# Mask bytes read as 8-bit floats, layer 1 folded inside the first chunk, and weight splits placed in the first and last pair

## The edit

The mask bytes stay bytes: they are laid out with 8 planes x 16 rows on the partitions and read by TensorE as 8-bit floats against a small bf16 matrix that holds the bits' powers, so that one product sums the planes; each product fills 32 columns of the array and 32 partitions of the result, four of them side by side. These sums are placed ahead of the S4 kernel's matmuls. GpSimd's elementwise work of the opening goes to VectorE. The fold into M1 and BW is placed between the steps of chunk 0's layer 0. The splits of Wc, Wqk, A2, Wf, Bm and the adapter rows move into the first pair, and the layer 3 weight is built in the last pair, without the trip through DRAM. Toeplitz rows 0 and 1 of a chunk are loaded ahead of its x, and x comes in four parts.

```diff
--- before.py
+++ after.py
...
-        planes = mid(0, 32, u8).rearrange("p (i s k n) -> p i s k n", i=KD, s=2, k=8)
-
-        halves = [BGF[:, 0:4 * D], stage[2].rearrange("p k n -> p (k n)"),
-                  stage[3].rearrange("p k n -> p (k n)")] + [
-                      w[:, :, :, :].rearrange("p s k n -> p (s k n)").bitcast(fp32) for w in (M1, Wqk, Wc)] + [
-                          mid(0, 8), mid(8, 8)]
-        planes16 = [a.bitcast(bf16).rearrange("p (k n) -> p k n", k=8) for a in halves]
+        planes = mid(0, 32, u8).rearrange("p (s g n) -> p s g n", s=2, g=32)
...
+        WEIGHTS = ((Wrf[:, :, :], A1W[:, :, :, 128:AW]), (a1s, A1W[:, :, :, 0:128]), (stage[1], Wc), (stage[0], Wqk),
+                   (a2s, A2), (stage[2], Wf), (bms, Bm))
...
             def load_x(c, first=False):
 
-                if not first:
-                    sp.wait_ge(sem["x1_ready"], c * KD)
-                sp.dma_start(xTc[:, :, :], xT.rearrange(kp, p=128)[:, :, bass.ds(c * TOK, TOK)]
-                             ).then_inc(sem["x_loaded"], 16)
-
-            def load_toeplitz(c, first=False):
-                for j in range(NJ):
+                for k in range(KD):
+                    if not first:
+                        sp.wait_ge(sem["x1_ready"], (c - 1) * KD + (k + 1))
+                    sp.dma_start(xTc[:, k, :], xT[128 * k:128 * k + 128, bass.ds(c * TOK, TOK)]
+                                 ).then_inc(sem["x_loaded"][k], 16)
+
+            def load_toeplitz(c, pairs, first=False):
+                for j in pairs:
...
+            for i in range(2):
+                half = slice(16 * i, 16 * i + 16)
+                sp.dma_start(planes[:, 0, half], masks_p[:, half]).then_inc(sem["masks"][i], 16)
+                sp.dma_start(planes[:, 1, half], masks_n[:, half]).then_inc(sem["masks"][i], 16)
             sp.dma_start(w1n, w1.rearrange(kp, p=128)).then_inc(ld["w1"], 16)
-            sp.dma_start(planes[:, :, 0], masks_p).then_inc(ld["masks"], 16)
-            sp.dma_start(planes[:, :, 1], masks_n).then_inc(ld["masks"], 16)
+            sp.dma_start(wcn, Wc1.rearrange(kp, p=128)).then_inc(ld["wcn"], 16)
...
-            load_toeplitz(0, first=True)
-
+            load_toeplitz(0, (0, 1), first=True)
             sp.wait_ge(sem["wq_tr"], KD)
             sp.dma_start(stage[0], WqkT.rearrange(kp, p=128)).then_inc(ld["wqk"], 16)
+            load_toeplitz(0, (2, 3), first=True)
             sp.wait_ge(sem["wq_tr"], 2 * KD)
-            sp.dma_start(stage[1], W3T.rearrange(kp, p=128)).then_inc(ld["w3t"], 16)
-            sp.wait_ge(sem["sw_ps"], 1)
+            sp.dma_start(stage[1], WcT.rearrange(kp, p=128)).then_inc(ld["wc"], 16)
+            sp.wait_ge(sem["m1_ps"], KD)
             sp.dma_start(bms, BmT).then_inc(ld["bm"], 16)
-            sp.wait_ge(sem["ag_ps"], 16)
-            sp.dma_start(la3, loraA).then_inc(ld["la3"], 16)
-            sp.dma_start(lb3, loraBT).then_inc(ld["lb3"], 16)
-            sp.wait_ge(sem["w2_ps"], 2)
-            sp.dma_start(wcn, Wc1.rearrange(kp, p=128)).then_inc(ld["wcn"], 16)
-            sp.wait_ge(sem["numbers_a"], 7)
-            sp.dma_start(wcs, WcT.rearrange(kp, p=128)).then_inc(ld["wc"], 16)
-            sp.wait_ge(sem["w2_ps"], KD)
-            sp.dma_start(a2s, A2T.rearrange(kp, p=128)).then_inc(ld["a2"], 16)
-            sp.wait_ge(sem["m1_ps"], KD + 1)
+            sp.wait_ge(sem["bw_ps"], 1)
             sp.dma_start(stage[2], W2fT.rearrange(kp, p=128)).then_inc(ld["wf"], 16)
 
-            sp.wait_ge(sem["w3_hi"], KD)
-            sp.wait_ge(sem["w3_lo"], KD)
-            sp.dma_start(w3d.rearrange("p (s k n) -> p s k n", s=NP, k=KD), W3s).then_inc(sem["w3_saved"], 16)
-            load_x(1)
-            load_toeplitz(1)
-            with sp.Fori(2, NCH) as c:
+            with sp.Fori(1, NCH) as c:
+                load_toeplitz(c, (0, 1))
                 load_x(c)
-                load_toeplitz(c)
-
-            sp.wait_ge(sem["q2_tr"], NCH * NJ)
-            sp.wait_ge(sem["w3_saved"], 16)
-            sp.dma_start(W3, w3d.rearrange("p (s k n) -> p s k n", s=NP, k=KD)).then_inc(ld["w3f"], 16)
+                load_toeplitz(c, (2, 3))
+
+            sp.wait_ge(sem["gelu_ready"], NCH * NJ)
+            sp.dma_start(lb3[:, :], loraBT).then_inc(ld["lb3"], 16)
+            sp.dma_start(la3[:, :], loraA).then_inc(ld["la3"], 16)
+            sp.wait_ge(sem["g2_ready"], NCH * KD)
+            for i in range(2):
+                sp.dma_start(w3s[i], W3T.rearrange(kp, p=128)[:, 2 * i:2 * i + 2]).then_inc(sem["w3t"][i], 16)
...
-            pl.wait_ge(ld["cst"], 16)
-            pl.wait_ge(sem["kargs"], 1)
-            G.tensor_tensor(MAG, bc(aa, [128, T, 64], 2), bc(cst[:, C_M:C_M + 64], [128, T, 64], 1),
-                            ALU.mult).then_inc(sem["mag_ready"], 1)
-
-            pl.wait_ge(sem["as_hi"], 1)
-            G.tensor_tensor(asn16[:, 1], asn, asn16[:, 0], ALU.subtract).then_inc(sem["as_lo"], 1)
-
-            pl.wait_ge(ld["masks"], 32)
-            pl.wait_ge(sem["big_args"], 1)
-            G.tensor_copy(planes16[0], planes[:, 0, 0]).then_inc(sem["numbers_p"], 1)
...
             pl.wait_ge(sem["idx_ready"], 2)
-            pl.wait_ge(sem["numbers_a"], 5)
-            for g in range(4):
+            pl.wait_ge(sem["w2_ps"], KD)
+            for g in range(HC):
                 pl.indirect_dma_start(bgs[:, g], None, Bs, bass.IndirectOffsetOnAxis(ap=bidx[:, g:g + 1], axis=0)
                                       ).then_inc(sem["bg_gathered"], 16)
-            biases_of(0)
-            for g in range(4, HC):
-                pl.wait_ge(sem["bg_lo"], g - 3)
-                pl.indirect_dma_start(bgs[:, g % 4], None, Bs, bass.IndirectOffsetOnAxis(ap=bidx[:, g:g + 1], axis=0)
-                                      ).then_inc(sem["bg_gathered"], 16)
-
-            pl.wait_ge(sem["wf_hi"], 1)
-            G.tensor_tensor(Wf[:, 1], stage[2], Wf[:, 0], ALU.subtract).then_inc(sem["wf_lo"], 1)
...
-            def numbers(i, s):
-
-                A(planes16[2 * i + s], planes[:, i, s], Cp).then_inc(sem["numbers_a"], 1)
...
-            for m in range(4, 10):
+            for m in range(4, 16):
                 adapters(m)
-            act.wait_ge(ld["masks"], 32)
-            numbers(1, 0), numbers(0, 1)
-            adapters(10), adapters(11), adapters(12), adapters(13)
+            act.wait_ge(sem["w2_bits"], 1)
+            for i in range(KD):
+                act.wait_ge(sem["w2_ps"], i + 1)
+                A(W2T[:, i, :], ZB[i][:, :], Cp, scale=rscl).then_inc(sem["w2_ready"], 1)
...
+            def split_hi(n):
+                full, split = WEIGHTS[n]
+                act.wait_ge(ARRIVED[n], 16)
+                A(split[:, 0], full, Cp, scale=SW).then_inc(sem["w_hi"], 1)
+
+            def m1_hi(k):
+                act.wait_ge(sem["m1_ps"], k + 1)
+                A(M1[:, 0, k, :], ZB[k][:, :], Cp, scale=SM1).then_inc(sem["m1_hi"], 1)
+
+            def adapter_rows_hi():
+
+                act.wait_ge(sem["bg_gathered"], 16 * HC)
+                act.wait_ge(sem["kd_written"], 32)
+                for g in range(HC):
+                    A(BG[:, 0, g, :], bgs[:, g], Cp, scale=SW).then_inc(sem["bg_hi"], 1)
+
+            def last_weight_hi(k):
+                act.wait_ge(sem["w3_sum"], k + 1)
+                A(W3[:, 0, k], w3s[k // 2][:, k % 2], Cp).then_inc(sem["w3_hi"], 1)
...
-                gates(c)
+                if first:
+                    split_hi(2), adapter_rows_hi()
+                exponent(c)
+                if first:
+                    split_hi(3), split_hi(4)
+                gated_hi(c)
                 x2_hi(c)
+                if first:
+                    split_hi(5), split_hi(6)
                 if with_next:
                     t1(cn, 0), t1(cn, 1)
                 act.wait_ge(sem["hbm_ready"], c + 1)
                 A(HBm[:, 0, :], gsb, Cp).then_inc(sem["hbm_hi"], 1)
                 if with_next:
                     t1(cn, 2)
-                if first:
-                    act.wait_ge(sem["w3_saved"], 16)
+                else:
+                    last_weight_hi(0), last_weight_hi(1)
...
+                if not with_next:
+                    last_weight_hi(2), last_weight_hi(3)
...
+            t1(0, 0), m1_hi(0)
+            t1(0, 1), t1(0, 2)
+            m1_hi(1)
             t1(0, 3)
-            numbers(3, 1)
             gelu(0, 0), gelu(0, 1)
-            t2(0, 0), gelu(0, 2), t2(0, 1), gelu(0, 3), t2(0, 2), t2(0, 3)
-            bg_hi(0, 4)
-
-            act.wait_ge(sem["w2_powers"], 1)
-            act.wait_ge(sem["w2_ps"], KD)
-            for i in range(KD):
-                A(W2T[:, i, :], ZB[i][:, :], Cp, scale=rscl).then_inc(sem["w2_ready"], 1)
+            t2(0, 0), gelu(0, 2), t2(0, 1), gelu(0, 3)
+            m1_hi(2)
+            t2(0, 2), t2(0, 3)
+            act.wait_ge(sem["bw_ps"], 1)
+            A(BW[:, 0, :], U[:, :], Cp, scale=SM1).then_inc(sem["bw_hi"], 1)
+            m1_hi(3)
```

(289 more changed lines are left out.)

77 lines of the change are left out of this document (22 added, 55 removed).

## What the kernel has to compute

```python
# layer 0: y = S4 convolution of x; h = layernorm(y); h = q(h) @ q(w1).T + b1; h = gelu(h); h = q(h) @ q(w3).T + b3
# layer 1, second half
coeffs = jnp.exp2(bits.astype(jnp.float32))
digits = pos_masks.astype(jnp.float32) - neg_masks.astype(jnp.float32)
W = jnp.einsum('k,koi->oi', coeffs, digits) / scale
y = jnp.einsum('bti,oi->bto', x, W)
...
x = x + _L0_ffn_ref(_L0_cond_ref(x, ...), ...)
x = x + _L1_ffn_ref(_L1_cond_ref(x, ...), ...)
x = x + _L2_ffn_ref(_L2_cond_ref(x, ...), ...)
x = x + _L3_ffn_ref(_L3_cond_ref(x, ...), ...)
```

## Baseline

| | |
|---|---|
| time, median of 3 runs | 500.64 us (499.64 to 502.82) |
| the profiled execution's own time | 501.96 us |
| its span in the trace | 500.1 us |
| busy: TensorE / VectorE / ScalarE / GpSimd | 434.0 / 346.1 / 205.4 / 78.8 us |
| TensorE busy, 0 to 45 us | 11.0 us |
| TensorE busy, 45 to 120 us | 61.3 us |
| VectorE busy, 0 to 45 us | 40.3 us |
| TensorE and VectorE busy, 260 to 340 us | 78.3 and 62.6 us |
| the chain that ended last: PE / DVE / DMA | 68% / 20% / 6% of the span |

### Profiler output for the unedited kernel

One profiled execution on the slowest core, in us unless ns is written; L12 is line 12 of the kernel. 1 busy time (PEld: TensorE's weight loads), 2 busy tenths in 40 slices (PEclk: granted clock), 3 DMA queues, 4 the chain that ended last, 5 costly groups with the idle time before them and its releaser, 6 DMA issues.

```text
span 500.1 us, 8244 instructions
## 1 busy us (share of the span) xinstructions
PE 434.0 (87%) x3291; PEld 236.4 (47%) x3304; DVE 346.1 (69%) x755; ACT 205.4 (41%) x287; POOL 78.8 (16%) x80
## 2 busy tenths in 40 slices
PE   0225977699879999999999999999997899999996
PEld 0225533244534646454555544565534455445553
DVE  7999587689559876778976777988576833334333
ACT  3595968716702456312266231254531243221110
POOL 3420126130212031001122001104740000000000
PEclk9999989799989999999999999999999999999999
DMA  8940657120660000042000025000120000011122
GB/s 274 407 154 5 190 204 228 53 76 10 201 216 4 3 1 0 1 169 85 3 2 1 2 72 180 0 0 0 35 90 1 1 1 1 0 43 63 71 80 84
DMA packets 19407, 37.66 MB, mean 75 GB/s; under 512 B 2576, under 2 KB 4656, under 8 KB 18992
## 3 DMA queue, kind: packets, MB, share of 16 engines
q1 hardware_dynamic: 18224, 34.87, 20.2%
q0 software_dynamic: 1152, 2.36, 1.7%
HBM read 31.90 MB, written 5.32 MB: 74 GB/s over the span
## 4 chain that ended last, share of the span: by engine, by line
PE 68%; DVE 20%; DMA 6%; issue 3%; ACT 2%; SPq 0%; DVEq 0%
PE out L1085 32%; PE out L1078 8%; PE row L1085 8%; PE row L1147 7%; DMA toeplitz<-s_kernels 5%; PE misc L1085 5%; PE row L1078 4%; PE turned L1078 2%; DVE mid L830 2%; DVE mid L829 2%; DVE mid L940 2%; DVE BG L678 1%; DVE qT L802 1%; ACT mid L478 1%; PE misc L1078 1%
## 5 line engine op out<-in xcount | busy, mean ns | idle before, releaser
L1085 PE MATMUL out<-mid,M 128*128 128x512 f16 x192 | 44.3, 379 | 2.8 <-DVE M L1042 1.5
L459 ACT ACTIVATE row_tiles<-row_tiles,cst,small 128x512 f32<-128x512 f32 x32 | 25.9, 810 | 47.8 <-DVE small L784 47.7
L1085 PE MATMUL row<-row_tiles,X 128*128 128x512 f16 x192 | 44.4, 379 | 1.1 <-DVE X L945 1.1
L1085 PE MATMUL out<-mid,Wc 128*128 128x512 f16 x192 | 43.3, 379 | 1.6 <-DVE mid L893 1.6
L1085 PE MATMUL out<-mid,Wf 128*128 128x512 f16 x192 | 43.7, 379 | 0.0
L1085 PE MATMUL out<-Wqk,mid 128*128 128x512 f16 x192 | 43.1, 379 | 0.2 <-DVE mid L913 0.2
L1147 PE MATMUL row<-toeplitz,x_in_chunk 128*64 128x512 f32 (+3 forms) x256 | 37.6, 447 | 5.8 <-DMA toeplitz<-s_kernels 5.8
L1062 DVE SCALAR_TENSOR_TENSOR toeplitz<-row,toeplitz 128x512 f16<-128x512 f32 x16 | 11.1, 692 | 37.0 <-ACT toeplitz L623 37.0
L359 POOL TENSOR_TENSOR row_tiles<-row_tiles,b_row 128x512 f32<-128x512 f32 x16 | 20.7, 1296 | 77.5 <-DVE row_tiles L819 77.4
L1147 PEld LDWEIGHTS row<-toeplitz,x_in_chunk 128*64 128x64 f32 x256 | 18.1, 140 | 26.7 <-issue 21.1
L1085 PEld LDWEIGHTS out<-mid,M 128*128 128x128 f16 x192 | 17.8, 98 | 26.7 <-DVE mid L849 5.8
(11 more groups left out here) (268 smaller groups left out, 853.6 us busy)
## 6 DMA issues: line engine op xcount, KB each, us to landing
toeplitz<-s_kernels SPq DMA_DIRECT2D x16, 512.0 KB, 4.6
x_in_chunk<-xT SPq DMA_DIRECT2D x4, 1024.0 KB, 6.3
out<-mid SPq DMA_DIRECT2D x16, 256.0 KB, 2.4
X<-w SPq DMA_DIRECT2D x2, 1024.0 KB, 15.3
mid<-masks_p SPq DMA_DIRECT2D x1, 2048.0 KB, 14.4
mid<-masks_n SPq DMA_DIRECT2D x1, 2048.0 KB, 18.8
Wf<-AsN SPq DMA_DIRECT2D x1, 1024.0 KB, 8.1
X<-WqkT SPq DMA_DIRECT2D x1, 1024.0 KB, 7.8
```

Source lines behind the costliest of these rows:

```text
L459: A(YM[:, j, :], YM[:, j, :], Id, bias=magic, scale=scale[:, j:j + 1]).then_inc(done, 1)
L1085: last = P.matmul(o, lhsT(a), rhs(b), start=start and n == 0, stop=stop and n == NP)
```

## Forecast, written ahead of the run

TensorE was taken to bound the paired chunks, busy 78.3 of 80 us, behind a serial opening. 500.6 - 22 - 1 - 3 + 5 + 3.5 = 483, set to 482 us as the first pair may hide more; 80% range 473 to 492.

## On the chip

Run time went down by 3.5%.

The changed kernel takes 482.62 us (481.65 to 484.16 in four executions), the kernel before 500.14 us (497.52 to 502.82): a ratio of 0.9645, 95% interval 0.9600 to 0.9689. A second measurement gave 482.78 against 500.51 us, 0.9665 (0.9604 to 0.9725).

The account below looks back on a forecast made before the run.

Parts of the forecast that it names:

- The opening was forecast 23 us shorter: Opening before the first paired matmul: 22 us less from plane sums, folds, layer 3 product and ScalarE, plus 1 us from GpSimd.
- The tail's term: Behind layer 0's last matmul of chunk 0: the folds into M1 (13.73 us) and BW (3.45 us) leave that place.
- The step that failed: In chunk 0: the moved folds cost about what the plane sums, estimated at 18 us for all four, had cost there.
- the layer 3 product's 3.4 us: In the opening: the layer 3 product, eight instructions, leaves it and saves an estimated 3.4 us.
- ScalarE's freed time: In the opening: ScalarE freed of its byte copies raises the saving from 20.6 to 22 us.
- each plane sum had waited for ScalarE's byte copies: In the opening: each of the four plane sums also waited for ScalarE to widen mask bytes; no separate size given.
- The front was forecast 1 us shorter: In the opening: VectorE no longer stretched beside GpSimd (4.97 us instruction), but takes two operations of about 2.28 us; 1 us gained.
- the forecast's slower case: Plane sums fail to overlap, delaying S4 kernels 10 us; folds stay on the chain; splits stall 12.5 us: 508 us; slower 0.05.
- Toeplitz waits were forecast at 3 us: In the pairs: Toeplitz rows loaded ahead of x save 3 us of waiting.
- The first pair was charged 5 us: In the first pair: 12.5 us of remainders on VectorE, which has 17.4 of 80 us free, stall TensorE 5 us.
- The last pair was charged 3.5 us: In the last pair: building the layer 3 weight there adds 3.5 us.

## Afterwards

### Why the prediction was right in its total, and where its steps missed

The forecast was 482 us and 482.6 was measured. The direction and the place, the opening, were right; but several terms were off, in both directions, and that they nearly cancelled is luck.

**The main cause.** The kernel before had a tail between the end of chunk 0's layer 0 and the first paired matmul, 22.0 us long. It is 4.9 us now, and 17 of the trace's 20 us come from there. Two things filled that tail side by side: the fold into M1 and BW on TensorE (13.73 and 3.45 us) and the weight splits on VectorE. Taking only one away gained nothing. Set against 501.8 us of the kernel before on their chip: with both put back the kernel took 493.9 us; with the splits moved but the fold put back 493.6; with the fold moved but the splits put back 498.2, where TensorE waited 17.13 us for the last split; with both moved, on two other occasions, 482.6 and 482.8 against 500.1 and 500.5. Moving both is worth about 2% (ratios of 0.9645 and 0.9665 against 0.9845). The other 1.5% is what remains with both put back (8 us by the medians, 11.2 by the traces): by the stages of its trace, the front (the stretch to the first convolution) is 2.9 us shorter, chunk 0 without the plane sums 4.7 us, the first pair without the Toeplitz waits 3.6 us and all behind it 2.1 us, while the tail is 2.1 us longer. What causes each of these parts no run separates.

**The opening was forecast 23 us shorter; its first paired matmul came 17.9 us earlier.** The tail's term came out (17.2 us forecast, 17.15 measured), but partly by luck: the forecast credited it to the fold alone and gave the splits' leaving no gain, and with the fold moved alone the tail stayed 21.4 us long. The step that failed is that the folds would cost in chunk 0 about what the plane sums had cost, and that the layer 3 product's 3.4 us and ScalarE's freed time would come on top. Chunk 0, from its first convolution to its last linear, went from 50.9 to 52.0 us, though the layer 3 product and ScalarE's byte copies had left it. One part is shown: the first convolution took 7.10 instead of 4.53 us, behind a TensorE idle stretch of 7.80 us; in a kernel that issues the adapter gathers later it took 7.24 us behind 4.46 us of idling, and 4.74 with that stretch filled by 20 matmuls. From 75 to 90 us the granted clock was 0.66 (before 0.96), and two steps of the first linear took 1.89 us each instead of 1.04; the rest of the loss stays open. The forecast also said that each plane sum had waited for ScalarE's byte copies. The trace of the kernel before shows no such wait: from 43 to 127 us TensorE waited 0.4 us for ScalarE, and that for another result, and some 13.5 us for VectorE. From 53 to 104 us ScalarE is now busy for 15.8 instead of 37.9 us, and chunk 0 is no shorter.

**Plane sums and folds on the chain were read as time that chunk 0 would lose with them.** With neither in it, chunk 0 took 46.2 to 46.9 us: 18 us of matmuls on the chain were worth 4 to 6 us. Behind them stood VectorE, busy for 32 to 33 of 43 us, and TensorE's granted clock: from 53 to 104 us it was 0.86 with the folds in chunk 0 and 0.65 with them put back behind it, where other matmuls ran longer (the second convolution 5.50 instead of 4.53 us). A chain shows what ended last, not what would end last next.

**The front was forecast 1 us shorter; the first convolution began 1.8 us earlier (0.9 in a second trace).** The forecast named one VectorE instruction stretched beside GpSimd, of 4.97 us. The trace of the kernel before has three, one beside each of GpSimd's operations:

```profile
6.30 3.63 POOL L336 TENSOR_TENSOR Wc<-row_tiles,cst 128x2048 f32<-128x2048 f32 x1 [5.87 <-DVE row_tiles L659]
6.49 3.48 DVE L663 TENSOR_SCALAR row_tiles<-row_tiles 128x32 f32<-128x32 f32 x1
...
24.60 3.72 POOL L344 CAST BG<-mid 128x4096 bf16<-128x4096 uint8 x1 [4.81 <-DVE Wqk L680]
24.78 3.57 DVE L683 TENSOR_SCALAR small<-cst,itf 128x8 f32<-128x8 f32 x1
```

and the changed kernel the same two of VectorE:

```profile
6.36 0.18 DVE L621 TENSOR_SCALAR row_tiles<-row_tiles 128x32 f32<-128x32 f32 x1
...
22.59 0.22 DVE L650 TENSOR_SCALAR small<-cst,itf 128x8 f32<-128x8 f32 x1
```

The third went from 4.97 to 1.23 us. That is 10.4 us less, and the two operations taken over cost VectorE 4.6 us. The S4 kernels were stored 4.65 us earlier (issued at 42.43 against 47.08). The Trainium skill, "GPSIMD Engine Reference", section 8 "Key points", says that GpSimd shares its SBUF interfaces with VectorE and contends with those of its instructions that run in a two-port performance mode or have two SBUF inputs. The three durations agree with contention, though the trace does not name the mode. Then some 2.3 us were lost to the adapter gathers, which the change issues at that time: with them issued later the convolution began at 49.4 instead of 51.7 us and the kernel took 479.5 us.

**The plane sums overlap in column groups**, as the sum assumed and the forecast's slower case denied: 64 matmuls of 512 columns took 4.96 us, where 16 of full width had taken 3.40. The Trainium skill, "TensorEngine Tiling (Array Packing)", section "Theoretical Speedup", gives up to four times for a dimension of at most 32. Here it was 3.40 against 1.24 us for a fourth of the work, 2.7 times. The mask operand is also 8-bit instead of bf16 now, and no run separates the two.

**Toeplitz waits were forecast at 3 us.** They were 2.88, 1.04 and 0.91 us in the three pairs before and none after, 4.8 us.

**The first pair was charged 5 us.** From the first paired matmul to chunk 2's convolution it takes 96.1 us, and 92.7 with both the splits and the fold put back: 3.4 us. With the splits alone put back it takes 94.7, but there its first 36 matmuls run 9.98 instead of 7.93 us, behind the wait of 17.13 us; without that an estimated 92.6. With the fold alone put back it takes 94.0, so the same splits cost only 1.3 us there. The largest stall is 2.98 us, for a remainder that stands behind two splits on VectorE.

**The last pair was charged 3.5 us and got 1.1 us shorter.** This term had the wrong sign. The layer 3 products fell where TensorE had idled; before, it ran on at a lower clock behind that idle stretch. The kernel before, BW's product in the last pair and the window around it:

```profile
386.46 4.45 PE L1085 MATMUL out<-mid,BW 128*128 128x512 f16 x12 [1.41 <-DVE mid L884]
```

```profile
386.00:393.00 7.00, 4.98 (x15) 1.84 (x16) 4.78 (x8) 2.53 (x4) 0.00 (x0) 0.76 0.00 0
```

and the changed kernel at the same places:

```profile
367.34 2.76 PE L1061 MATMUL out<-mid,BW 128*128 128x512 f16 x12 [1.42 <-DVE mid L843]
```

```profile
367.00:373.00 6.00, 5.26 (x20) 2.27 (x21) 4.94 (x9) 2.52 (x4) 0.00 (x0) 1.00 0.00 0
```

The same twelve matmuls take 4.45 us at a granted clock of 0.76 and 2.76 us at 1.00. That the added products keep the clock up is read from these two traces; no run took them out again.

So the opening's 5 us too many, and the charges for the first and the last pair, 6 us too many, nearly cancelled; the closeness of the total is luck and not a sign that the terms were right.

### What to carry to other kernels

Before a serial stretch is shortened, list every engine's work in it: where two engines run about equally long side by side, moving one alone can gain nothing; here only moving both gave 2%. A matmul that stands on the chain inside a phase that waits for another engine's round trips can cost far less than its duration (18 us of folds cost 5 in chunk 0 and 19 behind it), so such a phase is a place to try for work that would stand alone elsewhere. Whatever starts earlier may collide with something new: the gathers took back about 2.3 us of the front.

### What the runs showed of the hardware

TensorE's clock repaid work put into an idle stretch: behind 4.46 us of idling a convolution took 7.24 us at a granted clock of 0.63, and 20 useless matmuls in that stretch brought it to 4.74 us at 1.00. But such a gain can be lost at the next stall: behind the same wait of 2.98 us the granted clock was 1.00 in one kernel and 0.69 in the other, so a clock won in one stretch isn't yet time won at the end. What decides which of the two happens isn't settled by these runs. And VectorE was held for about as long as the GpSimd operation beside it ran: an instruction on 8 elements per partition took 3.57 us beside a GpSimd copy of 3.72 us, and 0.22 us in the kernel without that copy.
